# A fused gate-and-FFN layer on eight cores: five PSUM banks for the first FFN layer up to the second output tile, and x3's rounding one tick behind its scaling

## The chip, the cores and the metric

The kernel runs on 8 cores of one Trainium2 chip; each core computes one half (4096 tokens) of one of the 4 sequences, with no exchange between cores. The metric is the device time of the slowest core in microseconds. A measurement is the median of several executions.

## The reference

With x of shape 4 x 8192 x 1024, a layer norm (gamma 1 and beta 0 in the data), and `act_quant` (per token to 8 bits) and `weight_quant` (ternary, one scale for a matrix):

```
a  = LN(x)
v  = a @ value_W.T                       # 1024 x 1024
g  = sigmoid(a @ gate_W.T)               # 9 gates of 1024
o  = sum over 9 shifts s of roll(v, -s) * g[s]
x  = x + LN(LN(o) * gamma + beta)
x3 = act_quant(LN(x))                    # scaled, rounded, scaled back
h  = x3 @ weight_quant(w1).T             # 1024 -> 4096
h  = silu(depthwise_conv1d(h, 3 taps over tokens))
y  = act_quant(h) @ weight_quant(w2).T   # 4096 -> 1024
x  = x + LN(y)
```

## The kernel before

All engines run programs written out by hand over one common counter, the tick. Ticks 0 to 329 (NS = 330) are the gate stage; from tick F0 = NS on it is the FFN stage, and f = tick - F0 counts it. Order on an engine is the order of the code inside a tick; between engines semaphores order the work.

FFN stage. The tokens are cut into 11 periods (10 of 384 tokens, the last of 256). A period has 32 chunks of 128 hidden channels, so that the first layer has W1T = 352 chunks, one in each tick f. A chunk f goes through these steps:
- TensorE, L1227: 8 matmuls (128x128 weights, 386 columns) into one PSUM bank, `ps[:, W1_BANK[f]]`. Before them it waits for `s_st2` of the chunk that had this bank last, `W1_PREV[f]`.
- ScalarE, L1037: copy out of PSUM times the first conv tap into `cv` (at tick f from chunk 34 on; three ticks ahead before).
- VectorE, L786 (tick f) and L807 (tick f + 1): the second and third tap, both read the PSUM bank; L807 raises `s_st2` and so frees it.
- ScalarE, L1057 (tick f + 2): SiLU into the hidden ring (hsa, hsb, hsc).
- VectorE: absolute values (L889, L893), running maximum (L900), folds (L906, L911) of a period; TensorE transposes the maxima (L1239, bank 7), VectorE reduces them (L916), POOL works out the scales (L685 to L688), VectorE makes diagonals (L926), TensorE broadcasts them (L1246, bank 7; tick 46 for period 0), ScalarE copies the scale out (L1064).
- VectorE: scales the hidden values in pieces (L941), and casts each piece one tick later (L934), which raises `s_qc`.

The second layer (L1265) lags by LAG = 49 ticks. An output tile y of 128 tokens takes 32 x 2 matmuls of 512 columns into a pair of banks: 0 and 1 for even y, 2 and 3 for odd y. In a full period 6 such matmuls stand behind the 8 of the first layer in every tick. The first (y = 0) starts in tick 49, the second (y = 1) in tick 59. Each group of 8 hidden chunks waits for its cast (`s_qc`). The second-layer weights are loaded by one DMA on SyncE (L546). Output statistics are on VectorE (L713, L714), small scales on POOL, the eviction on ScalarE (L1151, 6 ticks after a tile), the residual addition on VectorE (L955).

PSUM banks of the first layer: bank 7 is for the transposes. Up to chunk 41 the code rotates over 4, 5, 6, 0, 1, 2, 3; from chunk 42 (NF1) on over 4, 5, 6. The first output tile waits for `s_st2` of all 42.

The last 11 of 33 token tiles (q from LATE = 22 on) have their norm, residual and quantization chain inside the FFN stage. Chain q starts at f = 55 + 20 (q - 22); OFFSETS gives each step's distance in ticks from there, as a pair (for early and for late tiles). For a late tile: X3 at 17 (ScalarE L1128: scale and bias, from POOL's L671), directly followed on ScalarE by a wait for it and by the rounding (L1131: adds the magic constant), then K3 at 19 (VectorE L869: cast to `kb`) and KOUT at 21 (store by ScalarE's queue). These stored rows are what SyncE loads transposed for a later period.

Inside one ScalarE tick the order is: copy (L1037), SiLU (L1057), scale copy (L1064), chain steps (SQ_A, SQ_B, OUT, SQ, X3 and rounding, KOUT), output eviction (L1151), output store (L1156).

Of the kernel before, what the change touches and what calls it, by code (L numbers as in the profile page):

```python
# [94 lines left out]
PARK_AT = {G_NUM[LAST[q]] + 3: q for q in PARKED}  # L95
UNPARK_AT = {CSTART[q] - 6: q for q in PARKED}
HRING = 80
OFFSETS = dict(SQ_A=(2, 2), D1=(4, 4), D2=(6, 6), SQ_B=(9, 8), RES=(12, 10), OUT=(14, 12), SQ=(15, 12), MAX=(17, 14), X3=(21, 17), K3=(23, 19), KOUT=(25, 21))
CH = {name: {c + off[q >= LATE]: q for q, c in enumerate(CSTART)} for name, off in OFFSETS.items()}


# [65 lines left out]
LAG = 49  # L167
W1T = HC * NP
FT = HC * NP + LAG
TAIL = 12  # L170

NF1 = 42
W1_BANK = [(4, 5, 6, 0, 1, 2, 3)[f % 7] if f < NF1 else 4 + f % 3 for f in range(W1T)]
W1_PREV = [max((g for g in range(max(f - 8, 0), f) if W1_BANK[g] == W1_BANK[f]), default=None) for f in range(W1T)]


NC1 = 34
# [36 lines left out]
def build_program():  # L214
# [160 lines left out]
    def tile_p(t):  # L375
        return 2 if t == HALO else 128
# [53 lines left out]
    with nc.Block() as block:  # L430
# [527 lines left out]
        def _(E):  # L958
# [17 lines left out]
            for tick in range(F0 + FT + TAIL):  # L976
# [146 lines left out]
                if q is not None:  # L1123
                    P = tile_p(CHAIN_TILE[q])
                    E.wait_ge(s_ab, q + 1)
                    if CHAIN_TILE[q] != HALO:
                        E.wait_ge(s_x2st[q % 8], x2st_done(q))
                    E.activation(acc[0:P, chain_slot(q), :], acc[0:P, chain_slot(q), :], AF.Identity, bias=cols["bm"][0:P, q:q + 1],  # L1128
                                 scale=cols["am"][0:P, q:q + 1]).then_inc(s_x3, 1)
                    E.wait_ge(s_x3, q + 1)  # L1130
                    E.activation(acc[0:P, chain_slot(q), :], acc[0:P, chain_slot(q), :], AF.Identity, bias=magic[0:P, 0:1]).then_inc(s_rnd, 1)  # L1131
                q = CH["KOUT"].get(tick)
# [25 lines left out]
        @block.tensor  # L1158
        def _(E):
            for s in range(NS):  # L1160
                for k in TP_BEFORE.get(s, ()):
                    p = T_NUM[k]
                    if k == 0:
                        E.wait_ge(s_idb, 16)
                    if p >= 4:
                        E.wait_ge(s_ev, p - 3)
                    E.wait_ge(s_x1b, k + 1)
                    tp = ps[:, bank(p), :].bitcast(BF16)
                    for kc in range(DC):
                        mm = E.transpose(tp[:, 128 * kc:128 * kc + 128], pr[:, k % 3, 128 * kc:128 * kc + 128], identb[:])  # L1170
                    mm.then_inc(s_mm, 1)
                if s == W_STEP:
                    E.wait_ge(s_ev, W_NUM - 3)
                    E.wait_ge(s_const, 16 * 4)
                    E.wait_ge(s_wsum, 1)
                    E.matmul(ps[:, bank(W_NUM), 0:2], onesf[:], wsum[:], start=True, stop=True).then_inc(s_mm, 1)
                u = bank(P_NUM[s])
                if P_NUM[s] >= 4:
                    E.wait_ge(s_ev, P_NUM[s] - 3)
                unit = max(v for v in range(NU) if USTART[v] <= s)  # L1180
                if s == USTART[unit]:
                    if unit >= 10:
                        E.wait_ge(s_gld[unit % 2], 16 * ((unit - 10) // 2 + 1))
                    elif unit:
                        E.wait_ge(s_gsw[unit % 2], 16 * ((unit + 1) // 2))
                if STEPS[s][0] == "v":
                    k = STEPS[s][1]
                    if k < NSTART:
                        E.wait_ge(s_ev, tiles_done(k))
                    else:  # L1190
                        E.wait_ge(s_x1t[x1_slot(k)], x1t_done(k))
                    for kc in range(DC):
                        if s == 0 and kc % 2 == 0:
                            E.wait_ge(s_val[kc // 2], 16)
                        for h in range(2):
                            mm = E.matmul(ps[:, u + h, :], x1T[:, x1_slot(k), kc, :], gate_t[:, unit % 2, kc, 512 * h:512 * h + 512],  # L1196
                                          start=(kc == 0), stop=(kc == DC - 1))
                    mm.then_inc(s_mm, 1)
                else:
                    t = STEPS[s][4]  # L1200
                    if s == G_STEP[0, 0, GROUPS[0].index(HALO)]:
                        E.wait_ge(s_hx, 1)
                    for kc in range(DC):
                        if t == HALO:
                            for g in range(4):
                                mm = E.matmul(ps[32 * g:32 * g + 2, u, 0:HN], hx[:, kc, :], gate_t[:, unit % 2, kc, HN * g:HN * g + HN],  # L1206
                                              start=(kc == 0), stop=(kc == DC - 1), tile_position=(0, 32 * g))
                        else:
                            for h in range(2):
                                mm = E.matmul(ps[:, u + h, :], x1T[:, t % 12, kc, :], gate_t[:, unit % 2, kc, 512 * h:512 * h + 512],  # L1210
                                              start=(kc == 0), stop=(kc == DC - 1))
                    mm.then_inc(s_mm, 1)
            E.wait_ge(s_ev, NPS - 2)
            for f in range(FT):
                if f < W1T:
                    p, hc = divmod(f, HC)
                    w = PER[p] + 2
                    if hc == 0:
                        E.wait_ge(s_k3w[p % 2], 16 * (p // 2 + 1))
                    if p == 0 and hc % 16 == 0:  # L1220
                        E.wait_ge(s_m1l[hc // 16], 16)
                    if W1_PREV[f] is not None:
                        E.wait_ge(s_st2, W1_PREV[f] + 1)
                    elif W1_BANK[f] < 4:
                        E.wait_ge(s_ev, NPS - 1 + W1_BANK[f] // 2)
                    for kc in range(DC):
                        mm = E.matmul(ps[:, W1_BANK[f], 0:w], m1_t[:, hc, 128 * kc:128 * kc + 128], k3w[p % 2][:, kc, 0:w],  # L1227
                                      start=(kc == 0), stop=(kc == DC - 1))
                    mm.then_inc(s_w1, 1)

                p = MTR_AT.get(f)
                if p is not None:
                    E.wait_ge(s_fold, 2 * p + 2)
                    if p:
                        E.wait_ge(s_scp, p)
                    else:
                        E.wait_ge(s_ev, NPS)
                    for tt in range(NTT[p]):
                        mm = E.transpose(ps[:, 7, 64 * tt:64 * tt + 64].bitcast(BF16), mfin[:, 128 * tt:128 * tt + 128], identb[:])  # L1239
                    mm.then_inc(s_mtr, 1)  # L1240

                p = SBC_AT.get(f)
                if p is not None:
                    E.wait_ge(s_diag, p + 1)
                    for tt in range(NTT[p]):
                        mm = E.matmul(ps[:, 7, 128 * tt:128 * tt + 128], onesf[:], diag[:, tt, :], start=True, stop=True)  # L1246
                    mm.then_inc(s_sbc, 1)

                p, hc = divmod(f - LAG, HC)
                if p >= 0:  # L1250
                    for s in range(hc * NTT[p], (hc + 1) * NTT[p]):
                        tt, kc = divmod(s, HC)
                        y = sum(NTT[:p]) + tt
                        u = 2 * (y % 2)
                        if kc == 0:
                            if y == 0:
                                E.wait_ge(s_ev, NPS)
                                E.wait_ge(s_st2, NF1)
                                E.wait_ge(s_m2l, 16)
                            if y >= 2:  # L1260
                                E.wait_ge(s_yev, y - 1)
                        if kc % 8 == 0:
                            E.wait_ge(s_qc, QCUM[p] + 4 * tt + kc // 8 + 1)
                        for h in range(2):
                            mm = E.matmul(ps[:, u + h, :], h_chunks(HC * p + kc, 1, 384)[:, 0, 128 * tt:128 * tt + 128], m2_t[:, kc, 512 * h:512 * h + 512],  # L1265
                                          start=(kc == 0), stop=(kc == HC - 1))
                        if kc == HC - 1:
                            mm.then_inc(s_wmm, 1)
                        elif tt == NTT[p] - 1 and kc % 4 == 3:
                            mm.then_inc(s_wrd, 1)  # L1270
# [46 lines left out]
```

## Time and profile before

| | |
|---|---|
| median of 3 runs | 2100.18 us (2097.6 to 2102.36) |
| the profiled execution | 2100.22 us |
| its span, slowest core (core 6) | 2098.3 us |
| spans of cores 0 to 7 | 2095.2, 2089.6, 2093.9, 2087.5, 2088.8, 2097.4, 2098.3, 2094.4 us |
| granted clock, mean of a core | 0.992 to 0.996 |
| TensorE, VectorE, ScalarE, POOL busy | 97%, 72%, 55%, 24% |
| FFN stage | from about 1167 us (first L1227) to the end |

The profile is of one execution on core 6. PE is TensorE's matmuls, PEld its weight loads, DVE VectorE, ACT ScalarE, POOL GpSimd, SPq SyncE's queue. "busy" is the time in which an engine executes; a bracket at the end of a timeline row is how long the engine stood idle before it, and what ended this. Times of the timeline are microseconds from the start of the span. Matmul records overlap each other: 8 matmuls of 386 columns take 1.47 us as a set and 1.31 us to the next set's start.

### The profile page before, as it was taken

What the parts mean: (1) busy time and instruction counts of PE and PEld (TensorE: products, weight loads), DVE (VectorE), ACT (ScalarE), POOL (GpSimd) and SP (SyncE); (2) the same over time, 40 slices, a digit from 0 to 9 for tenths busy, and PEclk for the clock granted to TensorE, in tenths of its full rate; (3) what the DMA queues carried; (4) which work ended last, traced back from release to release, by engine and by line L of the source; (5) the groups of instructions that cost most, each with busy time, mean ns of one, the idle gap of its engine ahead of it and who ended that gap; (6) DMA issues with size and microseconds to landing.
All of it is one profiled execution on the core that took longest, in us unless ns stands there. A gap on an engine that the chain in (4) does not pass through costs nothing.

```text
span 2098.3 us, 35173 instructions; the slowest of 8 cores (2087.5 to 2098.3 us)
## 1 busy us (share of the span) xinstructions
PE 2030.0 (97%) x10374; PEld 999.0 (48%) x10482; DVE 1518.1 (72%) x2279; ACT 1157.4 (55%) x1613; POOL 496.1 (24%) x856
## 2 busy tenths in 40 slices
PE   5999999979999999999999989999999999999997
PEld 2444444434444444444444545555554555555563
DVE  4256565427777753677765889999998899888885
ACT  2332223457766467988875655555555555544440
POOL 2000000125333302343420003332332333321112
PEclk9999999999999999999999999999999999999999
DMA  9778899999999589698976332122232221211112
GB/s 225 214 186 228 216 240 240 245 316 312 296 315 311 201 236 302 236 314 287 302 258 208 97 117 57 66 78 76 76 92 78 90 81 41 78 57 41 41 47 85
DMA packets 167141, 366.57 MB, mean 175 GB/s; under 512 B 69446, under 2 KB 77974, under 8 KB 161576
## 3 DMA queue, kind: packets, MB, share of 16 engines
q1 hardware_dynamic: 132776, 257.84, 40.2%
q10 hardware_dynamic: 32304, 85.51, 10.9%
q0 software_dynamic: 1872, 20.97, 6.4%
q8 instruction: 85, 1.39, 0.3%
q14 instruction: 104, 0.85, 0.1%
HBM read 282.87 MB, written 88.11 MB: 177 GB/s over the span
## 4 chain that ended last, share of the span: by engine, by line
PE 86%; DMA 4%; DVE 3%; issue 3%; ACT 2%; POOL 1%; SPq 1%; ACTq 0%; DVEq 0%; POOLq 0%
PE ps L1210 45%; PE ps L1227 18%; PE ps L1265 18%; PE ps L1196 4%; DMA v_dram<-gr 2%; DMA gate_t<-value_prep 1%; DVE cv L807 1%; DMA wf<-w_prep 1%; SPq L489 1%; ACT cv L1037 1%; PE ps L1206 0%; PE ps L1246 0%; DVE hsb L941 0%; DVE cv L786 0%; DVE yt L955 0%
## 5 line engine op out<-in xcount | busy, mean ns | idle before, releaser
L1210 PE MATMUL ps<-gate_t,x1T 128*128 128x512 bf16 x4513 | 993.2, 379 | 15.8 <-ACT accv L1004 9.4
L1210 PEld LDWEIGHTS ps<-gate_t,x1T 128*128 128x128 bf16 x4608 | 450.4, 98 | 556.0 <-issue 16.2
L1227 PE MATMUL ps<-k3w,m_t 128*128 128x386 bf16 (+1 forms) x2816 | 499.1, 323 | 15.8 <-DVE cv L807 15.3
L1009 ACT ACTIVATE gr<-ps 128x1024 bf16<-128x1024 f32 x288 | 292.8, 1020 | 392.8 <-PE ps L1210 335.0
L781 DVE TENSOR_TENSOR pr<-gr,vr 128x1024 bf16<-128x1024 bf16 x256 | 176.5, 689 | 299.9 <-ACT gr L1009 234.1
L1037 ACT ACTIVATE cv<-ps,cw_s 128x384 f32<-128x384 f32 (+1 forms) x352 | 200.5, 570 | 344.4 <-PE ps L1227 344.0
L1227 PEld LDWEIGHTS ps<-k3w,m_t 128*128 128x128 fp8e4 x2816 | 274.1, 98 | 229.0 <-issue 33.5
L801 DVE TENSOR_TENSOR acc<-acc,pr 128x1024 f32<-128x1024 f32 x224 | 272.7, 1217 | 0.0
L786 DVE SCALAR_TENSOR_TENSOR cv<-ps,cw_s,cv 128x384 f32<-128x384 f32 (+1 forms) x352 | 209.4, 595 | 74.4 <-ACT cv L1037 73.7
L1265 PE MATMUL ps<-m_t,hsa 128*128 128x512 fp8e4 x896 | 215.9, 379 | 0.1
L807 DVE SCALAR_TENSOR_TENSOR cv<-ps,cw_s,cv 128x384 f32<-128x384 f32 (+1 forms) x352 | 209.1, 594 | 0.0
L1265 PE MATMUL ps<-m_t,hsb 128*128 128x512 fp8e4 x768 | 187.1, 379 | 0.0
L1265 PEld LDWEIGHTS ps<-m_t,hsa 128*128 128x128 bf16 x896 | 87.4, 98 | 91.1 <-issue 0.8
L1196 PE MATMUL ps<-gate_t,x1T 128*128 128x512 bf16 x515 | 119.4, 388 | 11.7 <-ACT x1T L980 6.1
L1265 PEld LDWEIGHTS ps<-m_t,hsb 128*128 128x128 bf16 x768 | 75.0, 98 | 74.5
L1057 ACT ACTIVATE hsa<-cv,convb_s 128x384 bf16<-128x384 f32 (+1 forms) x160 | 93.6, 586 | 14.5 <-DVE cv L807 13.8
L1265 PE MATMUL ps<-m_t,hsc 128*128 128x512 fp8e4 x384 | 93.2, 379 | 0.0
L1196 PEld LDWEIGHTS ps<-gate_t,x1T 128*128 128x128 bf16 x528 | 51.6, 99 | 74.7 <-issue 17.8
L1057 ACT ACTIVATE hsb<-cv,convb_s 128x384 bf16<-128x384 f32 x128 | 77.8, 608 | 14.2 <-DVE cv L807 14.0
L1070 ACT ACTIVATE wf<-wf 128x1024 f32<-128x1024 f32 x64 | 67.2, 1051 | 30.3 <-DMA wf<-w_prep 30.1
L775 DVE TENSOR_TENSOR acc<-gr,accv 128x1024 f32<-128x1024 bf16 x26 | 31.6, 1220 | 72.2 <-ACT gr L1009 69.4
L1077 ACT ACTIVATE wf<-wf,exps_s,ws 128x1024 f32<-128x1024 f32 x64 | 78.8, 1231 | 0.7 <-DMA wf<-w_prep 0.7
(126 smaller groups left out, 1790.9 us busy)
## 6 DMA issues: line engine op xcount, KB each, us to landing
vr<-v_dram SPq DMA_DIRECT2D x262, 256.0 KB
wf<-w_prep SPq DMA_DIRECT2D x128, 512.0 KB, 7.8
gate_t<-gw_dram SPq DMA_DIRECT2D x18, 2048.0 KB, 11.6
gate_t<-gate_prep POOLq DMA_DIRECT2D x9, 2048.0 KB, 21.5
gw_dram<-gate_t ACTq DMA_DIRECT2D x9, 2048.0 KB, 20.1
xt<-x_tm SPq DMA_DIRECT2D x32, 512.0 KB, 6.7
x_dram<-acc ACTq DMA_DIRECT2D x32, 512.0 KB, 6.0
xt<-x_dram SPq DMA_DIRECT2D x32, 512.0 KB, 3.9
```

What stands on the lines that cost most here:

```text
L781: E.tensor_tensor(pr[0:P, n % 3, :], gr[0:P, g3, :], value[0:P, :], ALU.mult).then_inc(s_prod, 1)
L786: E.scalar_tensor_tensor(cv(f, n), ps[:, W1_BANK[f], 1:n + 1], cw[:, 3 * hc + 1:3 * hc + 2], cv(f, n), ALU.mult, ALU.add).then_inc(s_st1, 1)
L801: E.tensor_tensor(acc[0:P, q % NACC, :], acc[0:P, q % NACC, :], pr[0:P, m % 3, :], ALU.add).then_inc(s_add, 1)
L807: E.scalar_tensor_tensor(cv(i, n), ps[:, W1_BANK[i], 2:n + 2], cw[:, 3 * hc + 2:3 * hc + 3], cv(i, n), ALU.mult, ALU.add).then_inc(s_st2, 1)
L1009: E.activation(gr[:, GR_NUM[s] % 3, :], ps[:, u:u + 2, :], AF.Sigmoid).then_inc(s_ev, 1)
L1037: E.activation(cv(i, n), ps[:, W1_BANK[i], 0:n], AF.Copy, scale=cw[:, 3 * hc:3 * hc + 1]).then_inc(s_tap, 1)
L1057: E.activation(h_chunks(i, 1, n)[:, 0, :], cv(i, n), AF.Silu, bias=convb[:, hc:hc + 1]).then_inc(s_silu, 1)
L1077: E.activation(wf[:, c % NWF, :], wf[:, c % NWF, :], AF.Identity, bias=magic[:, 0:1], scale=ws[:, c // HC:c // HC + 1]).then_inc(s_wrnd, 1)
L1196: mm = E.matmul(ps[:, u + h, :], x1T[:, x1_slot(k), kc, :], gate_t[:, unit % 2, kc, 512 * h:512 * h + 512], start=(kc == 0), stop=(kc == D ...
L1210: mm = E.matmul(ps[:, u + h, :], x1T[:, t % 12, kc, :], gate_t[:, unit % 2, kc, 512 * h:512 * h + 512], start=(kc == 0), stop=(kc == DC - 1))
L1227: mm = E.matmul(ps[:, W1_BANK[f], 0:w], m1_t[:, hc, 128 * kc:128 * kc + 128], k3w[p % 2][:, kc, 0:w], start=(kc == 0), stop=(kc == DC - 1))
L1265: mm = E.matmul(ps[:, u + h, :], h_chunks(HC * p + kc, 1, 384)[:, 0, 128 * tt:128 * tt + 128], m2_t[:, kc, 512 * h:512 * h + 512], start=( ...
```

## The change

Two edits. The list of banks for the first layer is built chunk by chunk: each takes the bank that was used longest ago among 4, 5, 6, banks 0 and 1 up to chunk 41, and banks 2 and 3 up to chunk 56 (LAG + 8 = 57). So chunks 0 to 44 have the banks of before, chunks 45 and 46 take banks 2 and 3 (last used by 40 and 41), the rotation is over five banks (2, 3, 4, 5, 6) up to chunk 56, and from 57 on 4, 5, 6. `W1_PREV[f]` becomes f - 5 for chunks 45 to 59. Output tile 0 waits for the last chunk in banks 0 and 1 (chunk 39), tile 1 for the last in banks 2 and 3 (chunk 56).

The rounding of x3 gets an entry of its own in OFFSETS: (21, 18), where X3 has (21, 17). For the 22 early tiles it stays in X3's tick, directly behind it; for the 11 late ones it stands one tick later, behind that tick's copy, SiLU and other chain steps that come before it in the code.

```diff
--- before.py
+++ after.py
@@ -95,7 +95,7 @@
 PARK_AT = {G_NUM[LAST[q]] + 3: q for q in PARKED}
 UNPARK_AT = {CSTART[q] - 6: q for q in PARKED}
 HRING = 80
-OFFSETS = dict(SQ_A=(2, 2), D1=(4, 4), D2=(6, 6), SQ_B=(9, 8), RES=(12, 10), OUT=(14, 12), SQ=(15, 12), MAX=(17, 14), X3=(21, 17), K3=(23, 19), KOUT=(25, 21))
+OFFSETS = dict(SQ_A=(2, 2), D1=(4, 4), D2=(6, 6), SQ_B=(9, 8), RES=(12, 10), OUT=(14, 12), SQ=(15, 12), MAX=(17, 14), X3=(21, 17), RND=(21, 18), K3=(23, 19), KOUT=(25, 21))
 CH = {name: {c + off[q >= LATE]: q for q, c in enumerate(CSTART)} for name, off in OFFSETS.items()}
 
 
@@ -169,9 +169,12 @@
 FT = HC * NP + LAG
 TAIL = 12
 
-NF1 = 42
-W1_BANK = [(4, 5, 6, 0, 1, 2, 3)[f % 7] if f < NF1 else 4 + f % 3 for f in range(W1T)]
-W1_PREV = [max((g for g in range(max(f - 8, 0), f) if W1_BANK[g] == W1_BANK[f]), default=None) for f in range(W1T)]
+W1_BANK = []
+for _f in range(W1T):
+    _free = [4, 5, 6] + [b for b, until in ((0, 42), (1, 42), (2, LAG + 8), (3, LAG + 8)) if _f < until]
+    W1_BANK.append(min(_free, key=lambda b: max((g for g in range(_f) if W1_BANK[g] == b), default=-1)))
+W1_LAST = [max(g for g in range(W1T) if W1_BANK[g] // 2 == b) for b in range(2)]
+W1_PREV = [max((g for g in range(max(f - 12, 0), f) if W1_BANK[g] == W1_BANK[f]), default=None) for f in range(W1T)]
 
 
 NC1 = 34
@@ -1127,6 +1130,9 @@
                         E.wait_ge(s_x2st[q % 8], x2st_done(q))
                     E.activation(acc[0:P, chain_slot(q), :], acc[0:P, chain_slot(q), :], AF.Identity, bias=cols["bm"][0:P, q:q + 1],
                                  scale=cols["am"][0:P, q:q + 1]).then_inc(s_x3, 1)
+                q = CH["RND"].get(tick)
+                if q is not None:
+                    P = tile_p(CHAIN_TILE[q])
                     E.wait_ge(s_x3, q + 1)
                     E.activation(acc[0:P, chain_slot(q), :], acc[0:P, chain_slot(q), :], AF.Identity, bias=magic[0:P, 0:1]).then_inc(s_rnd, 1)
                 q = CH["KOUT"].get(tick)
@@ -1255,8 +1261,9 @@
                         if kc == 0:
                             if y == 0:
                                 E.wait_ge(s_ev, NPS)
-                                E.wait_ge(s_st2, NF1)
                                 E.wait_ge(s_m2l, 16)
+                            if y < 2:
+                                E.wait_ge(s_st2, W1_LAST[y] + 1)
                             if y >= 2:
                                 E.wait_ge(s_yev, y - 1)
                         if kc % 8 == 0:
```

## Rows read from the trace of the kernel before

**Rows 1.** The page's first part: busy us (share of the span) and instructions of each engine:
```profile
PE 2030.0 (97%) x10374; PEld 999.0 (48%) x10482; DVE 1518.1 (72%) x2279; ACT 1157.4 (55%) x1613; POOL 496.1 (24%) x856
```

**Rows 2.** Windows of the FFN stage: length, busy us of each engine, granted clock, DMA:
```profile
1244.00:1256.00 12.00, 12.00 (x66) 6.24 (x65) 9.68 (x17) 5.38 (x10) 0.00 (x0) 1.00 0.00 1
...
1500.00:1700.00 200.00, 196.39 (x1062) 103.20 (x1061) 184.07 (x307) 112.11 (x188) 64.16 (x111) 1.00 0.26 83
```

**Rows 3.** Waits of TensorE over the whole span: us in total, times, longest:
```profile
PE ps L1227 <- DVE cv L807: 15.3, 13, 5.1
```

**Rows 4.** Timeline, 1224 to 1245 us: start, duration, engine, instruction [idle before, releaser]:
```profile
1224.25 2.78 PE L1227 MATMUL ps<-k3w,m_t 128*128 128x386 bf16 x16
...
1228.22 0.61 DVE L807 SCALAR_TENSOR_TENSOR cv<-ps,cw_s,cv 128x384 f32<-128x384 f32 x1
...
1231.39 0.60 DVE L807 SCALAR_TENSOR_TENSOR cv<-ps,cw_s,cv 128x384 f32<-128x384 f32 x1
...
1232.09 0.61 ACT L1057 ACTIVATE hsb<-cv,convb_s 128x384 bf16<-128x384 f32 x1 [1.04 <-DVE cv L807]
...
1232.15 5.30 PE L1227 MATMUL ps<-k3w,m_t 128*128 128x386 bf16 x16 [5.12 <-DVE cv L807]
...
1232.44 0.60 DVE L807 SCALAR_TENSOR_TENSOR cv<-ps,cw_s,cv 128x384 f32<-128x384 f32 x1
...
1237.25 1.05 PE L1246 MATMUL ps<-diag,onesf_s 128*128 128x128 f32 x6
...
1238.39 0.49 ACT L1064 ACTIVATE hscale<-ps 128x384 f32<-128x384 f32 x1 [2.28 <-PE ps L1246]
...
1239.46 0.62 DVE L786 SCALAR_TENSOR_TENSOR cv<-ps,cw_s,cv 128x384 f32<-128x384 f32 x1 [2.60 <-ACT cv L1037]
...
1240.52 1.21 DVE L941 TENSOR_TENSOR hsa<-hsa,hscale 128x1024 int16<-128x1024 bf16 x1
...
1240.75 1.47 PE L1227 MATMUL ps<-k3w,m_t 128*128 128x386 bf16 x8 [1.14 <-DVE cv L807]
...
1242.70 0.41 DVE L934 CAST hsa<-hsa 128x1024 bf16<-128x1024 int16 x1
...
1244.23 1.46 PE L1265 MATMUL ps<-m_t,hsa 128*128 128x512 fp8e4 x6
```

**Rows 5.** Windows right after the long pause, and round a 2.23 us one:
```profile
1232.15:1237.45 5.30, 5.30 (x17) 2.74 (x18) 2.04 (x4) 1.64 (x3) 0.00 (x0) 0.50 0.54 221
...
1576.00:1584.00 8.00, 5.78 (x32) 2.91 (x31) 4.51 (x8) 6.02 (x9) 0.00 (x0) 1.00 0.01 2
```

**Rows 6.** DMA issues, 1215 to 1245 us: KB, us from issue to landing:
```profile
m_t<-m_dram SPq DMA_DIRECT2D x1, 4096.0 KB, 15.1
```

**Rows 7.** Timeline of SyncE's queue, 1219 us:
```profile
1218.89 0.33 SPq L546 DMA_DIRECT2D m_t<-m_dram  x1
```

**Rows 8.** Timeline, 1415 to 1421 us:
```profile
1415.86 1.24 ACT L1128 ACTIVATE acc<-acc,c_bm,c_am 128x1024 f32<-128x1024 f32 x1 [2.01 <-POOL c_scm L671]
...
1417.20 1.15 ACT L1131 ACTIVATE acc<-acc,exps_s 128x1024 f32<-128x1024 f32 x1
...
1418.25 0.56 ACT L1037 ACTIVATE cv<-ps,cw_s 128x384 f32<-128x384 f32 x1
...
1420.20 0.98 PE L1227 MATMUL ps<-k3w,m_t 128*128 128x386 bf16 x5 [1.47 <-DVE cv L807]
```

**Rows 9.** Timeline, 1578 to 1581 us:
```profile
1578.82 0.57 ACT L1037 ACTIVATE cv<-ps,cw_s 128x384 f32<-128x384 f32 x1
...
1579.49 0.62 DVE L786 SCALAR_TENSOR_TENSOR cv<-ps,cw_s,cv 128x384 f32<-128x384 f32 x1 [5.26 <-ACT cv L1037]
...
1580.78 1.47 PE L1227 MATMUL ps<-k3w,m_t 128*128 128x386 bf16 x8 [2.23 <-DVE cv L807]
```

**Rows 10.** Timeline, 1848 us:
```profile
1848.88 1.30 PE L1227 MATMUL ps<-k3w,m_t 128*128 128x386 bf16 x7 [1.03 <-DVE cv L807]
```

**Rows 11.** Timeline, a usual tick of ScalarE:
```profile
1358.05 0.58 ACT L1037 ACTIVATE cv<-ps,cw_s 128x384 f32<-128x384 f32 x1 [1.52 <-PE ps L1227]
```

## The prediction

> **What bounds the kernel now.** I began with the busy shares [rows 1]. TensorE is busy for 97% of the span, VectorE for 72%. The windows of the FFN stage say more: in 1500 to 1700 us TensorE is busy 196.4 of 200 us and VectorE 184.1 [rows 2]. So TensorE sets the pace and VectorE follows with 8% to spare. TensorE's records are modelled, so I read the places where it stands still, not its busy sum. The waits give them: in the first layer (L1227) it waits 13 times for VectorE's last tap (L807), 15.3 us together, 5.1 us at the longest [rows 3]. The reader is to see that only these waits can be won: the change removes no matmul.
>
> **The first stall, in ticks.** Call f the first-layer chunk and st2(f) its L807. TensorE needs st2 of the chunk that used its bank last. Before the stall it runs chunks 43 and 44 (16 matmuls from 1224.25, to 1227.03) [rows 4]. From chunk 42 on the code rotates over banks 4, 5, 6, so chunk 45 wants st2(42), which ends at 1231.39 + 0.60 = 1231.99; chunk 45 starts at 1232.15, after 5.12 us [rows 4]. VectorE is that far behind because the absolute values, maxima, folds and diagonal scales of period 0 stand between its taps. Chunks 45 and 46 then take 5.30 us where 16 such matmuls took 2.78 or, in sets of 8, 2 x 1.47 = 2.94: the granted clock is 0.50, the 1.2 GHz level [rows 4, 5]. The second layer begins at 1244.23, when the cast at 1242.70 has freed its first piece and chunk 49 is done.
>
> **Part one, the banks.** The new rotation gives chunks 45 to 59 other predecessors: f minus 5 instead of f minus 3 up to chunk 59, and from 60 on f minus 3 as before. Up to chunk 44 nothing changes, so the trace can be replayed from there.
> - Chunk 45 needs st2(40), which ends at 1228.22 + 0.61 = 1228.83; it starts at about 1228.97 instead of 1232.15 [rows 4]. That is 3.2 us.
> - The idle time is then 1.9 us. I take the clock as kept: in the window round the 2.23 us stall at 1580 it is 1.00 [rows 5, 9]. Chunks 45 and 46 end at 1228.97 + 2.94 = 1231.91, the broadcast (L1246) takes its 0.9 to 1232.8, and chunks 47, 48, 49 (1.31 each to the next) end by 1236.9; they need st2(42) to st2(44), of which st2(43) ends at 1233.04 already [rows 4].
> - What is late next is VectorE and ScalarE. ScalarE runs the SiLU of 42 at 1232.09 whatever TensorE does. Behind it stand in order the copy of 45 (to 1233.2), SiLU 43 (to 1233.75), the scale copy (0.49, to 1234.15) and the copy of 46 (to 1234.65), by durations of 0.58, 0.61 and 0.49 with 0.1 of overlap [rows 4]. VectorE then runs its two taps (0.52 each to the next start) to 1235.8, the scaling of the first piece (1.21) to 1237.0, the next two taps to 1238.0 and the cast (0.41) to 1238.4. The second layer starts at 1238.5.
> - That is 1244.23 - 1238.5 = 5.7 us earlier. Of it 3.2 is the bank, the rest the half clock (some 2.2 up to chunk 47) and the two waits in front of chunks 48 and 49 (1.14 [rows 4], and 1.9 with the one after it), less 1.6 us of a new wait for that cast.
> - Second-layer weights: issued 1218.9, landed 15.1 us later, 1234.0 [rows 6, 7]. They are 4.5 us ahead of the new start; were they later, they would bind.
> - The new wait of output tile 1, st2(56) in front of its first matmul at chunk 59: chunk 59 itself wanted st2(56) before. I cost it at nothing. What hides it: at that tick each chunk has 2.6 us (1.31 of either layer) and VectorE is one to two ticks behind. Without cover it would hold tile 1, and everything behind it in TensorE's queue, by one VectorE tick, about 2.4 us.
> - From chunk 50 on TensorE's period is 2.6 us and VectorE is busy 9.7 of 12 us [rows 2]. VectorE reached chunk 46 at 1239.46 and would reach it at about 1234.75, only 4.7 us earlier, one less than TensorE; with 2.3 us of idle in 12 it makes that up in some four ticks. I take the whole 5.7. The lower end of the term is 4.7, or 3.3 if the clock halves all the same (2.4 lost); the upper is 7.4, where the cast comes before chunk 49 ends.
>
> On the clock the rows show both: half after the 5.12 us pause, full round the 2.23 us one. The Trainium skill (TensorE: Matmul & The Clock Gate, A second HAM failure mode: psum-queue depth-cycling) says that short TensorE pauses between groups that cycle through PSUM banks can throw the clock back and forth; by it the 1.9 us pause could cost what the 5.1 us one does, and the sum would end 2.4 us higher. With it the trace agrees only for the long pause.
>
> The time is that of the slowest core, core 6 in this execution, and the trace is its own.
>
> **Part two, the rounding.** In the FFN stage X3 (L1128, 1.24 us) and the rounding (L1131, 1.15 us) stand together 11 times in front of the next copy (L1037) on ScalarE. Now the rounding stands behind the next tick's copy and SiLU. No instruction goes away; its wait for X3 is past by then. For the 11 places I looked at TensorE right behind them. Eight show no stall; I cost them at nothing, as the late copy reached TensorE's next bank before TensorE did. Three do:
> - 1420.20: TensorE idle 1.47. X3 ends at 1417.10, the copy starts at 1418.25 [rows 8]. Without the rounding in between it starts 1.2 us earlier, so does the chain copy, L786, L807, and the stall shrinks to 0.3: 1.2 won.
> - 1580.78: idle 2.23. Here X3, the rounding and an output eviction stand in a row, copy at 1578.82 [rows 9]. 1.2 won, 1.0 left.
> - 1848.88: idle 1.03 [rows 10]. All of it, 1.0.
> Sum 3.4 us; the ends are nothing (rival 1) and 4.7, all three stalls gone. The other seven stalls (15.3 - 5.1 - 1.9 - 4.7 = 3.6 us) follow VectorE's own heavy ticks and stay. The rounding costs its 1.15 us one tick later: ScalarE idles 1.52 us per usual tick waiting for TensorE [rows 11], which hides it. If that cover were gone the next copy would be 1.15 late. The cast to K3 on VectorE, two ticks after X3, stands behind the copy of its own tick, which on ScalarE stands behind the rounding; so it never waits, and neither do the store after it nor SyncE's transposed load. POOL's queue is not touched, and no DMA moves.
>
> **The sum.** 5.7 + 3.4 = 9.1 us off the profiled execution's 2100.22 us (span 2098.3 and 1.9 around it): 2091.1. The median of the runs is 2100.18, practically the same. What a measurement of this kernel can tell from no change is about 0.2%, 4.2 us; so "faster" begins below 2096.0.
>
> **Rivals.**
> - Only the banks work. The three copies are late because X3 itself waits for POOL's scale (ScalarE idle 2.01 before it [rows 8]), and something other than the rounding, say VectorE's queue, ends the stall. Against: at the largest of them VectorE idles 5.26 us until the copy comes [rows 9]. It gives 2100.2 - 5.7 = 2094.5. Chance 0.13.
> - VectorE binds. After the stall it has less time in hand, so part of the gain comes back as waits in the ticks up to the end of period 1. For: 92% busy [rows 2]. It gives 1 to 4 us back, around 2093.5. [...] Chance 0.13.
> - The clock falls after the shorter pause too: 2.4 us less, 2093.5. Chance 0.06.
> - The change does not do what it says: the stall is ended by something else than the bank (the diagonal scales, ready at about 1231 for the broadcast behind chunk 46), the stall moves there, and both parts together bring under 4 us: about 2098. Against: the banks' chain fits to 0.15 us. Chance 0.10.
> - Slower: the rounding now stands in front of the copy of the tick after, at 11 places, and where ScalarE has under 1.15 us of idle there TensorE stalls by up to 1.15 us: 12.7 us in all, less the 5.7 of the banks, 2107. It decides where an output eviction falls in the same tick (one of the 11). Against: the idle of 1.52. Chance 0.03.
>
> **How the numbers follow.** The forecast, both parts, has 0.55. Its own range is 2088 to 2094: the upper ends together are 12.1 us (2088.1), the lower ones 4.7 and some 2 us (2093.5), and the runs shown spread 2 us either way. The first three rivals end by 2094.5, some of their mass over it; I set 2087.5 to 2095.8, leaving out some 0.14 above and 0.05 below. Faster: 0.55 + 0.13 + 0.12 + 0.05 = 0.85. Same: 0.12, the stall that moves and the lower ends of the others. Slower: 0.03.
>
> **What would show it.** In the changed profile: one idle of about 1.9 us at chunk 45 and chunk durations of 1.47 behind it with the clock at 1.00; a second layer that starts 9.5 us after chunk 45's start, just behind a cast; the stalls at about 1420 and 1580 at 0.3 and 1.0, that at 1848 gone; L1227's waits at 15.3 - 5.1 - 1.9 + 1.9 - 3.4 = about 7 us, beside the new 1.6 at the second layer. Wrong would be: matmuls of 0.32 us after the pause, new waits of L1227 between chunks 50 and 100, a wait of the second layer for the weights' DMA, or stalls one tick behind the 11 roundings.

## The result, and the profile after

The changed kernel takes 2092.69 us (median of 6 runs), the kernel before 2099.88 us (6 runs): the medians differ by 7.2 us. Two of the six executions of the changed kernel fell into a slower state that the chip has (2168.74 and 2314.3 us); the ratio, from the others, is 0.9961, with a 95% interval of 0.9947 to 0.9976. So it is faster by 5.0 to 11.1 us. The forecast was a gain of 9.1 us, to 2091.1 us. That lies inside this interval, so only the timelines below show which of its steps missed. The profiled execution of the changed kernel has its longest core at 2091.1 us (a span; its time is 2092.69). Two cores' spans, longest and shortest:

```profile
core 4: 2079.7 us, clock 0.997
...
core 7: 2091.1 us, clock 0.995
```

Line numbers have moved: the first layer is now L1233 (was L1227), its last tap L810 (L807), the first tap's copy L1040 (L1037), the second layer L1272 (L1265), the first piece's scaling L944 (L941) and cast L937 (L934), X3 L1131 (L1128), the rounding L1137 (L1131).

The waits of TensorE, to be held against [rows 3] (us in total, times, longest):

```profile
PE ps L1233 <- DVE cv L810: 6.6, 9, 1.9
...
PE ps L1272 <- DVE hsa L937: 2.2, 1, 2.2
```

15.3 us in 13 waits have become 6.6 in 9, and a wait of the second layer for the cast of its first piece is new, 2.2 us. The timeline of the place of the long pause, core 7, against [rows 4]:

```profile
1225.05 0.33 PE L1245 MATMUL ps<-identb_s,mfin 128*128 128x128 bf16 x3 [0.62 <-DVE mfin L914]
...
1229.18 0.61 DVE L810 SCALAR_TENSOR_TENSOR cv<-ps,cw_s,cv 128x384 f32<-128x384 f32 x1
...
1229.94 2.77 PE L1233 MATMUL ps<-k3w,m_t 128*128 128x386 bf16 x16 [1.92 <-DVE cv L810]
...
1232.55 0.83 PE L1252 MATMUL ps<-diag,onesf_s 128*128 128x128 f32 x6
...
1233.21 4.08 PE L1233 MATMUL ps<-k3w,m_t 128*128 128x386 bf16 x24
...
1234.64 0.47 ACT L1067 ACTIVATE hscale<-ps 128x384 f32<-128x384 f32 x1
...
1236.74 1.22 DVE L944 TENSOR_TENSOR hsa<-hsa,hscale 128x1024 int16<-128x1024 bf16 x1
...
1238.92 0.42 DVE L937 CAST hsa<-hsa 128x1024 bf16<-128x1024 int16 x1
...
1239.49 2.41 PE L1272 MATMUL ps<-m_t,hsa 128*128 128x512 fp8e4 x6 [2.19 <-DVE hsa L937]
...
1241.70 2.24 PE L1233 MATMUL ps<-k3w,m_t 128*128 128x386 bf16 x8
...
1243.77 1.46 PE L1272 MATMUL ps<-m_t,hsa 128*128 128x512 fp8e4 x6
```

The reader is to see three things. Chunk 45 starts at 1229.94, 0.15 us behind the end of st2(40) (1229.18 + 0.61), after 1.92 us of idle; its 16 matmuls take 2.77 us, so there the clock is kept. Chunks 47 to 49 are one set of 24, and the cast that follows ends at 1239.34, 0.15 us before the second layer starts, which is 9.55 us behind chunk 45 (9.5 were forecast). But now the second layer's first 6 matmuls take 2.41 us, where they take 1.46, and the 8 behind them 2.24 for 1.47. The windows say why (the column before the DMA share is the granted clock):

```profile
1229.94:1232.71 2.77, 2.77 (x18) 1.78 (x19) 2.37 (x7) 2.08 (x4) 1.18 (x3) 1.00 0.90 389
...
1239.49:1241.70 2.21, 2.21 (x7) 0.78 (x8) 2.21 (x4) 1.32 (x3) 0.00 (x0) 0.58 0.00 0
...
1241.70:1244.00 2.30, 2.30 (x11) 1.15 (x10) 1.21 (x3) 0.00 (x0) 0.00 (x0) 0.66 0.00 0
```

Behind the first pause the clock is at 1.00. Behind the second one, of 2.19 us, the windows show 0.58 and 0.66, the mean of a stretch at the 1.2 GHz level and one at 2.4 GHz: the clock has fallen for a while. On core 4 of the same execution it does not, and that core is 1.7 us faster from here on:

```profile
1229.74 1.46 PE L1272 MATMUL ps<-m_t,hsa 128*128 128x512 fp8e4 x6 [2.19 <-DVE hsa L937]
...
1231.03 1.47 PE L1233 MATMUL ps<-k3w,m_t 128*128 128x386 bf16 x8
```

**Two intervals.** Between fixed points of the FFN stage the cores of a kernel agree to some 0.1 us, but for a wait of 0.2 us that some show and for what a fallen clock adds (up to 1.7 us). Behind the long pause of the kernel before this varies from core to core, so that A below spreads over 1 us. The gate stage, whose code has not changed, varies by up to 20 us between the cores of one execution. So I compare two intervals of each core's own timeline, in one execution of each kernel. The first, A, goes from the transposed maxima of period 0 (behind chunk 42) to chunk 63, which starts with a small wait in every kernel. The rows of before, and of after:

```profile
1224.09 0.33 PE L1239 MATMUL ps<-identb_s,mfin 128*128 128x128 bf16 x3 [0.61 <-DVE mfin L911]
...
1279.83 1.47 PE L1227 MATMUL ps<-k3w,m_t 128*128 128x386 bf16 x8 [0.32 <-DVE cv L807]
```

```profile
1276.78 1.47 PE L1233 MATMUL ps<-k3w,m_t 128*128 128x386 bf16 x8 [0.32 <-DVE cv L810]
```

A is 1279.83 - 1224.09 = 55.7 us before (54.7 to 55.7 over the cores) and 1276.78 - 1225.05 = 51.7 after (50.0 on core 4). The second, B, goes from chunk 63 to the end of the last matmul:

```profile
2059.79 28.02 PE L1265 MATMUL ps<-m_t,hsa 128*128 128x512 fp8e4 x128
```

```profile
2059.83 20.88 PE L1272 MATMUL ps<-m_t,hsa 128*128 128x512 fp8e4 x95
```

B is 2087.81 - 1279.83 = 808.0 before and 2080.71 - 1276.78 = 803.9 after. So the slowest cores differ by 4.0 in A, 4.1 in B and by nothing behind the last matmul (10.4 us in both); the changed kernel's slowest core begins A 1.0 later, which is the gate stage's spread. That makes 7.1 us, and the spans, 2098.3 and 2091.1, differ by as much but for rounding. That the medians differ by 7.2 too is partly chance, as the gate stage is in them.

The three places of the rounding, against [rows 8], [rows 9] and [rows 10]:

```profile
1412.30 1.24 ACT L1131 ACTIVATE acc<-acc,c_bm,c_am 128x1024 f32<-128x1024 f32 x1 [1.49 <-POOL c_scm L674]
...
1413.45 0.56 ACT L1040 ACTIVATE cv<-ps,cw_s 128x384 f32<-128x384 f32 x1
...
1414.42 1.14 ACT L1137 ACTIVATE acc<-acc,exps_s 128x1024 f32<-128x1024 f32 x1
...
1415.53 1.47 PE L1233 MATMUL ps<-k3w,m_t 128*128 128x386 bf16 x8
```

```profile
1572.91 0.57 ACT L1040 ACTIVATE cv<-ps,cw_s 128x384 f32<-128x384 f32 x1
...
1573.88 1.14 ACT L1137 ACTIVATE acc<-acc,exps_s 128x1024 f32<-128x1024 f32 x1
...
1574.87 1.47 PE L1233 MATMUL ps<-k3w,m_t 128*128 128x386 bf16 x8 [0.98 <-DVE cv L810]
...
1576.48 0.58 ACT L1040 ACTIVATE cv<-ps,cw_s 128x384 f32<-128x384 f32 x1 [0.49 <-PE ps L1233]
```

```profile
1841.79 1.47 PE L1233 MATMUL ps<-k3w,m_t 128*128 128x386 bf16 x8
```

In the first, the copy stands right behind X3, the rounding behind it, and the chunk at 1415.53 starts with no wait, where 1.47 us stood. In the second the wait is 0.98 instead of 2.23, and the next copy but one waits for TensorE (0.49 us), not TensorE for it: the rounding is hidden. In the third, the chunk at 1841.79 has no wait, where 1.03 us stood.

### The profile page after: what moved, and what is told of

Its sections match the earlier page's. It is cut to its first block, busy times and chain, and to the rows that moved or that the text cites. A ratio compares the mean times of both kernels' runs of the same rounds, so it can differ in the third digit from the quotient of the medians.

```text
span 2091.1 us, 35282 instructions; the slowest of 8 cores (2079.7 to 2091.1 us)
## 1 busy us (share of the span) xinstructions
PE 2036.6 (97%) x10482; PEld 999.1 (48%) x10482; DVE 1519.1 (73%) x2279; ACT 1157.8 (55%) x1613; POOL 492.5 (24%) x856
## 4 chain that ended last, share of the span: by engine, by line
PE 85%; DMA 4%; DVE 3%; issue 3%; SPq 2%; ACT 2%; POOL 1%; ACTq 0%; DVEq 0%; POOLq 0%
PE ps L1216 45%; PE ps L1272 18%; PE ps L1233 18%; PE ps L1202 2%; SPq L492 2%; DMA wf<-w_prep 2%; DMA gate_t<-value_prep 1%; DVE cv L810 1%; DMA v_dram<-gr 1%; ACT cv L1040 0%; PE ps L1212 0%; DVE hsb L944 0%; ACT wf L1080 0%; DVE cv L789 0%; PE ps L1252 0%
## 5 line engine op out<-in xcount | busy, mean ns | idle before, releaser
L1233 PE MATMUL ps<-k3w,m_t 128*128 128x386 bf16 (+1 forms) x2816 | 497.0, 322 | 7.0 <-DVE cv L810 6.6
L1040 ACT ACTIVATE cv<-ps,cw_s 128x384 f32<-128x384 f32 (+1 forms) x352 | 200.8, 571 | 341.3 <-PE ps L1233 341.0
L1233 PEld LDWEIGHTS ps<-k3w,m_t 128*128 128x128 fp8e4 x2816 | 273.9, 98 | 218.7 <-issue 21.9
L1272 PE MATMUL ps<-m_t,hsa 128*128 128x512 fp8e4 x896 | 216.8, 380 | 2.2 <-DVE hsa L937 2.2
L810 DVE SCALAR_TENSOR_TENSOR cv<-ps,cw_s,cv 128x384 f32<-128x384 f32 (+1 forms) x352 | 209.0, 594 | 0.0
L1272 PE MATMUL ps<-m_t,hsb 128*128 128x512 fp8e4 x768 | 187.1, 379 | 0.0
L1272 PEld LDWEIGHTS ps<-m_t,hsa 128*128 128x128 bf16 x896 | 87.5, 98 | 93.9 <-issue 4.1
L1272 PEld LDWEIGHTS ps<-m_t,hsb 128*128 128x128 bf16 x768 | 75.0, 98 | 74.6
L1060 ACT ACTIVATE hsa<-cv,convb_s 128x384 bf16<-128x384 f32 (+1 forms) x160 | 94.0, 588 | 13.9 <-DVE cv L810 13.4
L1272 PE MATMUL ps<-m_t,hsc 128*128 128x512 fp8e4 x384 | 93.2, 379 | 0.0
L1060 ACT ACTIVATE hsb<-cv,convb_s 128x384 bf16<-128x384 f32 x128 | 78.1, 610 | 14.6 <-DVE cv L810 14.4
```

The source lines that it names most:

```text
L810: E.scalar_tensor_tensor(cv(i, n), ps[:, W1_BANK[i], 2:n + 2], cw[:, 3 * hc + 2:3 * hc + 3], cv(i, n), ALU.mult, ALU.add).then_inc(s_st2, 1)
L1040: E.activation(cv(i, n), ps[:, W1_BANK[i], 0:n], AF.Copy, scale=cw[:, 3 * hc:3 * hc + 1]).then_inc(s_tap, 1)
L1060: E.activation(h_chunks(i, 1, n)[:, 0, :], cv(i, n), AF.Silu, bias=convb[:, hc:hc + 1]).then_inc(s_silu, 1)
```

## The experiments

All ran beside the kernel before. The gate stage varies by more than what is looked for, so that the ratios' intervals are wide; A and B decide, each from one execution with its eight cores. Below, "half" counts the cores (of 8) whose matmuls behind the pause named ran at the lower clock. Four kernels ran too few times for a ratio of their own ("none").

| kernel | ratio to before (95%) | A, us | B, us | half |
|---|---|---|---|---|
| before | | 54.7 to 55.7 | 808.0 (2 cores), 809.5 (6) | 8, long pause |
| changed | 0.9961 (0.9947 to 0.9976) | 51.7; 50.0 on 1 core | 803.9 to 804.3 | 7 |
| banks_only | 0.9966 (0.9942 to 0.9990) | 51.7; 50.0 on 6 | 808.0 (2), 809.5 (6) | 2 |
| round_only | 0.9967 (0.9932 to 1.0001) | 54.5 to 55.6 | 804.3 | 8, long pause |
| fill1 | 0.9953 (0.9929 to 0.9976) | 51.7; 50.0 on 3 | 804.3 | 5 |
| fill2 | 0.9948 (0.9923 to 0.9972) | 50.0 | 804.3 | 0 |
| banks47 | none | 51.4 to 51.7; 50.0 on 4 | 804.3 | 4 |
| cast_same | 0.9960 (0.9941 to 0.9978) | 49.2 | 804.3 | 0 |
| x3_later | 0.9952 (0.9933 to 0.9970) | 51.7; 50.0 on 4 | 803.1 | 4 |
| combo | 0.9946 (0.9926 to 0.9965) | 49.2 | 803.1 | 0 |
| two_chunks | none | 51.7; 50.0 on 4 | 804.3 | 4 |
| round_two_later | none | 51.7; 50.0 on 3 | 804.9 | 5 |
| before_fill | none | 53.0 | 808.0 (3), 809.5 (5) | 0, long pause |

### The parts alone

```diff
 # banks_only, against the changed kernel
-X3=(21, 17), RND=(21, 18), K3=(23, 19)
+X3=(21, 17), RND=(21, 17), K3=(23, 19)
```

> The changed kernel with the rounding back in X3's tick. By my account of the two traces the banks are worth 3.0 to 4.0 us (3.2 at chunk 45, the old half clock and two small waits won, a 2.19 us wait for the first cast and 1.7 us of a new half clock lost) and the rounding 3.9. So: 3 to 4 us under the kernel before, the stalls of 1.47, 2.23 and 1.03 back. Rival (the rounding brings nothing alone, the banks all): 7 us under, those stalls gone.

```diff
 # round_only, against the kernel before
-X3=(21, 17), K3=(23, 19)
+X3=(21, 17), RND=(21, 18), K3=(23, 19)
...
+                q = CH["RND"].get(tick)
+                if q is not None:
+                    P = tile_p(CHAIN_TILE[q])
                     E.wait_ge(s_x3, q + 1)
```

> The kernel before with the rounding one tick later, banks as before. Theory: 3.9 us under the kernel before (stalls 1.47 to 0 to 0.3, 2.23 to 1.0, 1.03 to 0), and 1.5 more on a core where the 2.23 us stall was followed by a half clock; the 5.1 us stall unchanged. Rival (both parts win the same time, so they do not add): 0 to 1 us.

The waits of the first layer, banks only and then rounding only:

```profile
PE ps L1233 <- DVE cv L810: 10.4, 11, 2.2
```

```profile
PE ps L1230 <- DVE cv L807: 11.9, 12, 5.1
```

With the banks alone only A falls, by 4.7 to 5.7 us where the clock is kept and by 1.7 less where it is not; the longest wait left is the 2.2 us one. With the rounding alone only B falls, by 3.7 us from 808.0 and by 5.2 from 809.5. Each part works in its own stretch, so they add, and the rivals (one part brings all, or both the same) are out. The ratios could not have told: they put each part alone at about 7 us, with intervals of 2 to 12 and of 0 to 14 us. The 1.5 us between 808.0 and 809.5 are a half clock too. Core 7 of the kernel before, behind its wait of 2.22 us:

```profile
1575.43 1.97 PE L1227 MATMUL ps<-k3w,m_t 128*128 128x386 bf16 x8 [2.22 <-DVE cv L807]
...
1577.19 2.68 PE L1265 MATMUL ps<-m_t,hsb 128*128 128x512 fp8e4 x6
```

Where core 6 takes 1.47 [rows 9], this core's set takes 1.97 and the second layer's 2.68. The rounding removes that as well, since the wait left is 0.98.

### Which pause lets the clock fall

```diff
 # fill1, against the changed kernel (before chunk f's wait for its bank)
+                    if f == 45:
+                        E.wait_ge(s_st2, 39)
+                        for kc in range(DC):
+                            E.matmul(ps[:, 0, 0:w], m1_t[:, hc, 128 * kc:128 * kc + 128], k3w[p % 2][:, kc, 0:w],
+                                     start=(kc == 0), stop=(kc == DC - 1))
```

> The changed kernel with 8 matmuls of no use (into bank 0, which chunk 38 has left) in front of chunk 45, 1.3 us of work inside the 1.92 us pause; they end before chunk 45 can start, so no start moves. Theory (the clock falls because the pauses of 1.92 and 2.19 us stand 7.6 us apart and count together): the matmuls of the second layer behind the second pause run at 1.46 instead of 2.4 to 2.8 us, 1.7 us won against the changed kernel, 9 under the kernel before. Rival (the 2.19 us pause alone does it): nothing changes, 7.3 under the kernel before, clock 0.5 to 0.6 behind the second pause as now.

```diff
 # fill2, against the changed kernel (behind output tile 0's wait for chunk 39)
+                            if y == 0:
+                                for kc2 in range(DC):
+                                    E.matmul(ps[:, 0, 0:386], m1_t[:, 0, 128 * kc2:128 * kc2 + 128], k3w[1][:, kc2, 0:386],
+                                             start=(kc2 == 0), stop=(kc2 == DC - 1))
```

> The changed kernel with 8 matmuls of no use into bank 0 behind chunk 49, 1.3 us of work inside the 2.19 us wait for the first cast. Both theories: the wait left is 0.9 us, the clock stays at 1.00, the second layer starts where it did and 1.7 us are won: 9 us under the kernel before. If the clock falls all the same, neither pause is its cause.

Timelines, fill1 (core 0) and fill2 (core 7):

```profile
1233.16 2.77 PE L1238 MATMUL ps<-k3w,m_t 128*128 128x386 bf16 x16 [0.61 <-DVE cv L810]
...
1242.70 2.60 PE L1277 MATMUL ps<-m_t,hsa 128*128 128x512 fp8e4 x6 [2.19 <-DVE hsa L937]
```

```profile
1244.00 1.47 PE L1269 MATMUL ps<-k3w,m_t 128*128 128x386 bf16 x8
...
1246.35 1.46 PE L1276 MATMUL ps<-m_t,hsa 128*128 128x512 fp8e4 x6 [0.88 <-DVE hsa L937]
...
1247.64 1.47 PE L1233 MATMUL ps<-k3w,m_t 128*128 128x386 bf16 x8
```

With the first pause down to 0.61 us the set behind the second still takes 2.60, and the clock falls on 5 of 8 cores, where it fell on 22 of 40 with both pauses: my theory that the two pauses count together fell, and the rival (the second alone) stands. With the second down to 0.88, behind 8 matmuls of no use (L1269), all eight cores stay at 1.46 and A is 50.0 on all of them, 5.7 us under core 6 of before. The extra work costs nothing (the second layer starts as late as before, 14.4 us behind the maxima) and takes back 1.7 us on a core whose clock had fallen.

```diff
 # banks47, against the changed kernel
... (in the list of free banks)
-for b, until in ((0, 42), (1, 42), (2, LAG + 8), (3, LAG + 8))
+for b, until in ((0, 47), (1, 47), (2, LAG + 8), (3, LAG + 8))
```

> The changed kernel with banks 0 and 1 in the rotation up to chunk 46 instead of 41, so that chunks 45 and 46 use what 38 and 39 have left and wait for nothing; the broadcast behind them then waits for the diagonals. From the transposed maxima to chunk 63's start (the interval I compare; 54.5 to 55.7 us before, 51.7 or 50.0 now) both theories see no gain, since the second layer waits for the cast, which VectorE and ScalarE set. Theory (the second pause alone sets off the half clock, the more likely the longer it is; it grows from 2.19 to about 2.7 us): 51.7 on nearly all cores. Rival (the pauses count together, and the first is now about 1.1): 50.0 on most.

```profile
1234.04 0.91 PE L1252 MATMUL ps<-diag,onesf_s 128*128 128x128 f32 x6 [1.44 <-DVE diag L929]
...
1241.46 2.72 PE L1272 MATMUL ps<-m_t,hsa 128*128 128x512 fp8e4 x6 [2.59 <-DVE hsa L937]
```

The pause in front of chunk 45 is gone, and one of 1.44 stands in front of the broadcast instead, then one of 2.59 in front of the second layer. Four of eight cores fell to half, neither nearly all nor few: both theories miss. That a longer pause makes the fall likelier is not shown. Over the six executions of kernels that have the 2.19 us pause it fell on 27 of 48 cores; behind the 1.92 to 1.95 us pause in front of chunk 45 on none of 64 (eight executions). The second layer starts where it did, so banks are no longer what it waits for.

```diff
 # before_fill, against the kernel before
+                    if f == 45:
+                        for b, until in ((0, 39), (2, 41), (3, 42)):
+                            E.wait_ge(s_st2, until)
+                            for kc in range(DC):
+                                E.matmul(ps[:, b, 0:w], m1_t[:, hc, 128 * kc:128 * kc + 128], k3w[p % 2][:, kc, 0:w],
+                                         start=(kc == 0), stop=(kc == DC - 1))
```

> The kernel before with 24 matmuls of no use (banks 0, 2, 3, as chunks 38, 40, 41 leave them) inside its 5.12 us pause. They end before chunk 45 can start. Theory (the pause is priced twice, once as idle and once as the half clock behind it): chunk 45 starts as before, 8.1 us behind the transposed maxima; chunks 45 and 46 take 2.8 instead of 4.3 to 5.3 us, and the interval to chunk 63 falls from 54.5 to 55.7 to about 53.4 on every core. Rival (the clock falls for another reason, as the weights' DMA at the same time): 54.5 to 55.7 as before.

```profile
1238.79 2.77 PE L1233 MATMUL ps<-k3w,m_t 128*128 128x386 bf16 x16 [0.40 <-DVE cv L807]
...
1244.68 1.47 PE L1233 MATMUL ps<-k3w,m_t 128*128 128x386 bf16 x8 [0.83 <-DVE cv L807]
...
1248.17 1.46 PE L1271 MATMUL ps<-m_t,hsa 128*128 128x512 fp8e4 x6
```

Chunk 45 (1238.79) still starts 8.1 us behind the transposed maxima, its set takes 2.77, and A is 53.0 on every core (53.4 expected). So of the long pause's price in the kernel before, 1.5 to 2.7 us was the clock, and the weights' DMA, which ran all the same, is not its cause. The remaining 3.0 us down to 50.0 is what the banks give by their starts alone.

### How many chunks need the banks

```diff
 # two_chunks, against the changed kernel
-(2, LAG + 8), (3, LAG + 8)
+(2, 47), (3, 47)
```

> The changed kernel with banks 2 and 3 in the rotation up to chunk 46 instead of 56. Theory (of the five banks only the two that chunks 45 and 46 take are worth anything; behind them the wait for the cast and the second layer's matmuls give VectorE time enough): the same pauses of 1.94 and 2.19 us, interval to chunk 63 of 50.0 or 51.7. Rival (the wider rotation up to chunk 59 carries the gain): new waits of chunks 48 to 56 as before the change, interval 52 to 54.

The same pauses, 1.94 and 2.19 us, and the same two values of A. Only chunks 45 and 46 need the two banks; the five-bank rotation from 47 to 56 gives nothing, and so output tile 1's new wait costs nothing in either form.

### What is left: the cast and X3's place

```diff
 # cast_same, against the changed kernel (VectorE)
-                if f - 1 in QI_AT:
+                if f - 1 in QI_AT and QI_AT[f - 1] != (0, 0):
... (behind the scaling of piece i)
+                    if (p, i) == (0, 0):
+                        E.wait_ge(s_qi, 1)
+                        E.tensor_copy(piece, piece.bitcast(I16)).then_inc(s_qc, 1)
```

> The changed kernel with the cast of the first piece of period 0 right behind its scaling on VectorE, not behind the next tick's two taps (1.05 us). Theory (that cast is the wait in front of the second layer, and the pause of 2.19 us sets off the half clock): the pause falls to about 1.2 us, the second layer starts 1.0 earlier, the clock stays at 1.00 on all cores; the interval falls from 51.7 to 49.1 us. That is 2.6 us for a core with the half clock, 10 under the kernel before. Rival (the weights' DMA or VectorE's later work binds): the pause or the interval stays at 50.0 or above.

```diff
 # x3_later, against the changed kernel
-X3=(21, 17), RND=(21, 18), K3=(23, 19), KOUT=(25, 21)
+X3=(21, 18), RND=(21, 19), K3=(23, 20), KOUT=(25, 22)
```

> The changed kernel with X3, rounding, K3 and the store each one tick later for the late tiles. X3 stands in front of ScalarE's copy and waits up to 2.3 us for POOL's scale at chunk 171; one tick later the scale is there. Theory (what is left of the stall at 1575 us, 0.98, comes from X3 waiting for POOL): from chunk 63 to the end 804.0 to 804.3 falls to about 803.1. Rival (it comes from the sum of work on ScalarE in those ticks): unchanged, or a new stall where X3 and an eviction share a tick (f = 193).

The combined kernel, combo, has both edits.

> Both last edits together. Interval to chunk 63 of 49.1, and 803.1 from there to the end: 3.5 us under the changed kernel where its clock falls, some 10.5 to 11 under the kernel before.

The combined kernel, longest core:

```profile
1231.41 2.77 PE L1236 MATMUL ps<-k3w,m_t 128*128 128x386 bf16 x16 [1.92 <-DVE cv L810]
...
1240.11 1.45 PE L1275 MATMUL ps<-m_t,hsa 128*128 128x512 fp8e4 x6 [1.34 <-DVE hsa L948]
```

The pause is 1.34 us, the second layer starts 0.85 earlier, the clock is kept on all eight cores in both kernels with this edit, and A is 49.2 (49.1 expected). X3 one tick later takes the last of the 1575 us stall and the 0.22 us wait near 1415: B is 803.1 (803.1 expected), and X3 waits for POOL's scale once, 1.3 us, on core 7, where it waited 9 times, 9.2 us, in the changed kernel. The step also takes the output eviction out of X3's tick near 1575 us, so whether the wait for POOL or the two in one tick made that stall is not separated; a new wait of 0.24 us some 465 us behind the maxima is the price. The combined kernel has 49.2 + 803.1 = 852.3 us in the two intervals, 3.3 under the 855.6 of most cores of the changed one, and 11.4 under core 6 of before. It is the best version here; its ratio, 0.9946 (0.9926 to 0.9965), overlaps that of the changed kernel, so by the clock on the wall the step between them is not shown, by the intervals it is.

```diff
 # round_two_later, against the changed kernel
-RND=(21, 18)
+RND=(21, 19)
```

> The changed kernel with the rounding two ticks behind X3, in the tick of the cast to K3. The prediction said that the rounding costs nothing because K3's cast on VectorE stands behind a copy that stands behind the rounding on ScalarE. Here that order is gone: K3 must wait for the rounding (about 1.2 us, behind the copy and the SiLU) at 11 places. Theory: VectorE shows 11 waits for L1137 of about 1 us; from chunk 63 to the end 804.3 grows by some tenths up to 5 us, where VectorE has no slack. Rival (ScalarE is far enough ahead anyway): no wait, 804.3 or less, since the copy of the tick in between is freed.

Who waited for the rounding, core 1 (us, times):

```profile
  DVE kb L872: 3.3, 8
```

8 waits of 0.4 us on the mean, not 11 of 1, and B is 804.9 on all cores, 0.6 more than 804.3: VectorE reaches the cast late enough to hide most of it. In the changed kernel nobody waits for L1137. One tick is the right distance; that the order makes it free was right.

## Why the prediction was right, and where not

- **The bank as the cause of the pause.** Right: idle 1.9 forecast, 1.92 measured; chunk 45 3.2 us earlier (8.06 to 4.89 us behind the maxima), as forecast.
- **What is late next.** Right: the cast. The second layer was to start 9.5 us behind chunk 45 and starts 9.55. Its weights, issued at 1219.85, landed 13.9 us later, 5.7 us ahead of it, and did not bind.
- **"I take the clock as kept."** This step failed, at the second pause. Behind the 1.9 us pause the clock is indeed kept, but my own replay had made a second pause, in front of the second layer, and I costed it as idle only. I had put it at 1.6 us; it is 2.19, as the set of 24 ends sooner than I had it, and behind it the clock falls on 7 of 8 cores, 1.7 us. fill2 shows it: with that pause filled A is 50.0 on all cores, and 55.7 - 50.0 is the 5.7 of the forecast. The evidence I took, a clock of 1.00 round the 2.23 us stall [rows 5], was one core's; six of the eight cores of that same execution fell to half there. The rival of the clock named the right mechanism and the wrong pause; it had a chance of 0.06. By the Trainium skill (TensorE: Matmul & The Clock Gate, A second HAM failure mode: psum-queue depth-cycling) short TensorE pauses between groups that cycle through PSUM banks can throw the clock back and forth. The traces agree with it for one such pause and not for the other: behind the 2.2 us wait for a bank near 1575 us the clock fell on 17 of 24 cores (the kernel before, banks_only, before_fill), behind the 1.92 to 1.95 us one in front of chunk 45 on none of 64. The 2.19 us pause, with 27 of 48, waits for a cast and not for a bank. I had weighed this rival against the rows of one core.
- **The rounding.** The mechanism was right, the size somewhat small: 3.4 forecast, 4.1 measured on the slowest cores. The three waits shrank by 3.75 us together; a chunk that waits costs some 0.15 us beside the idle time shown, as the set before it is drawn as 1.47 us where the next one would start after 1.31, and two waits went altogether. The stall at 1580 went to 0.98 (1.0 forecast), that at 1848 went; that at 1420 went to nothing on this core (0.3 forecast; 0.22 on core 6 and in most of the other kernels, whose B is therefore 804.3). On the six cores with the half clock behind the 2.2 us stall it is worth 5.2 to 5.6 us; those 1.5 us were missing from the forecast.
- **Only the banks work** (0.13) is refuted by round_only, where B falls with the banks of before. **Slower** (0.03): no new wait stands one tick behind a rounding; the 9 waits of the first layer are all at places that had one before.
- **VectorE binds** (0.13) did not come about: chunk 63 follows the second layer's start at the same distance with and without the gain, 35.6 us. **The stall moves to the diagonals** came about only in banks47, where the bank's wait is gone (1.44 us there), and there it did not cost time.
- **The sum.** 5.7 - 1.7 in A, 3.4 + 0.7 in B, 1.0 lost to a later start of the slowest core: 7.1. The last two terms nearly cancel, and neither was in the forecast; the 1.0 is luck of the gate stage. The range of 2087.5 to 2095.8 held the 2092.69, as it took in a clock loss of 2.4.

## What to carry to other kernels

Replay a removed wait until the next one shows, and price every pause twice, as idle and as the clock behind it, the new ones too; read all cores before calling a clock kept. A few matmuls of no use (1.7 us here), or an instruction moved by one place on the engine that the pause waits for (2.5 us), can be worth half as much as the two banks (4.0 us in A). When several buffers are freed, ask for how many steps they are needed: here for two chunks of 352.

## What the hardware did that I had not expected

The same pause of 2.19 us, at the same place, is followed by the half clock on some cores and not on others of one execution (7 of 8 in the changed kernel; 2, 5, 4, 4 and 5 of 8 in the five other kernels with this pause). At this place it costs 1.4 to 1.7 us, near 1575 us 1.5. A pause of 1.34 us or shorter at that place was never followed by it (0 of 24 cores), one of 2.6 us (banks47) on 4 of 8, so no oftener. Behind the 1.92 to 1.95 us pause in front of chunk 45 it came on 0 of 64, behind the 2.2 us one near 1575 us on 17 of 24. Whether the length decides or what stands around the pause is open: at the place in front of the second layer no run tried a length between 1.34 and 2.19 us.
